# Seven wo tiles of 128 tokens and 448-column projection products in a cross-attention and expert kernel

## The diff under test

wo and all that follows it up to the scatter work on tiles of 128 tokens across batches: seven in place of eight. A batch's transposed output is written into the one or two tiles that its tokens belong to (`parts`), so the tile of index g (1 to 7) is made in the place of batch g, and the first pair has one wo product only. The tokens of the residual are loaded a second time, in tiles (`xt`). In chunks 0 to 2 of the pairs after the first, the high weights meet the high and the low tokens in one product of 448 columns, and each chunk takes both SC banks: ScalarE copies the second half to `pt`, VectorE adds the first into `qf`, and the split into high and low reads `qf`. In the first pair's first chunk the product with the late low weights comes last, one pair of weight splits comes after the first chunk's, and the first score maximum comes ahead of a subtraction of keys. At the end the order of the last logits, the transposes and the zeroing products is new.

```diff
+        def parts(g):
+            n = 16 * g
+            both = [(g - 1, 128 - n, 0, n), (g, 0, n, S - n)]
+            return [p for p in both if p[3]]
+        def pe_proj_wide(c):
+            w = c // 2
+            for h in range(2):
+                bank = SC[h]
+                m = 2 * (c % 2) + h
+                ms = slice(128 * m, 128 * m + 128)
+                for k in range(KT):
+                    nc.tensor.matmul(bank[:, 0:4 * S].rearrange("p (u t) -> p u t", u=2), wTh[w][:, k, ms], xb[:, k, :, :],
+                                     start=k == 0, stop=False)
+                    last = nc.tensor.matmul(bank[:, 0:2 * S], wTl[w][:, k, ms], xTh[:, k, :], start=False, stop=k == KT - 1)
+            last.then_inc(pj, 1)
...
# TensorE, body(p)
-                pe_proj(0, SC[0])
+                pe_proj_wide(0)
                 if p:
                     pe_prefix(pe, p - 1)
                 pe_attn(pe, B, 1, PJ[1])
                 pe_oT(pe, A, 0, T[1])
                 if p == 0:
                     pe_gw_mean(pe)
-                pe.wait_ge(expd, B + 1)
-                pe_proj(1, SC[1])
+                pe.wait_ge(pj_sum, 6 * p + 2)
+                pe_proj_wide(1)
                 pe_oT(pe, B, 1, T[2])
                 if p == 0:
                     pe.wait_ge(w_lo, 7)
-                pe_wo(pe, A, 0, PJ[0])
-                pe.wait_ge(pj_lo, 4 * p + 5)
-                pe_proj(2, SC[0])
+                if p:
+                    pe_wo(pe, A, 0, PJ[0])
+                pe.wait_ge(pj_sum, 6 * p + 4)
+                pe_proj_wide(2)
                 pe_wo(pe, B, 1, PJ[1])
-                pe_x2T(pe, A, 0, T[0])
-                pe.wait_ge(pj_lo, 4 * p + 6)
+                if p:
+                    pe_x2T(pe, A, 0, T[0])
+                pe.wait_ge(pj_sum, 6 * p + 6)
                 pe_proj(3, SC[1])
...
# TensorE, after the last pair
-            pe_logit(pe, NB - 2, 0)
-            pe_x2T_half(pe, 0, T[1])
-            pe_idle(T[2], 2)
-            pe_x2T_half(pe, 1, T[0])
+            pe_logit(pe, NB - 2, 0, (0, 1))
             pe.wait_ge(expd, NB)
             pe_open(SC[0])
+            pe_x2T_half(pe, 0, T[1])
+            pe_open(GB[0][0])
+            pe_x2T_half(pe, 1, T[0])
+            pe_open(SC[1])
+            pe_logit(pe, NB - 2, 0, (2, 3))
             pe_logit_last(pe)
-            pe_open(SC[1])
+            pe_open(GB[0][1])
...
-            for w in range(2):
-                pe_open(GB[0][w])
             pe_gu_first(pe)
...
# ScalarE
+            def half_pj(p, c):
+                act.wait_ge(pj, 4 * p + c + 1)
+                for h in range(2):
+                    copy(pt[:, h, :], SC[h][:, 2 * S:4 * S], pj_copy)
...
             def hi_o(g, a, bank):
                 act.wait_ge(o_T, g + 1)
-                copy(oTh[a][:, :, :], bank[:, 0:4 * S].rearrange("p (k t) -> p k t", k=4), o_hi)
+                if g > 2:
+                    act.wait_ge(wo_mm, g - 2)
+                v = bank[:, 0:4 * S].rearrange("p (k t) -> p k t", k=4)
+                for t, c, r, n in parts(g):
+                    ins = nc.scalar.activation(oTh[t % 3][:, :, c:c + n], v[:, :, r:r + n], ACT.Copy)
+                ins.then_inc(o_hi, 1)
...
                 if more:
+                    half_pj(p + 1, 0)
                     hi_c(A + 2, 0)
                     hi_pj(p + 1, 0, SC[0])
...
                 if more:
                     hi_o(A, 0, T[1])
+                    half_pj(p + 1, 1)
                     hi_c(A + 3, 1)
                     hi_pj(p + 1, 1, SC[1])
                 hi_o(B, 1, T[2])
                 if more:
+                    half_pj(p + 1, 2)
                     hi_v(A + 2, 0)
                     hi_pj(p + 1, 2, SC[0])
...
# VectorE
+            def sum_pj(p, c):
+                n = 2 * (3 * p - 3 + c)
+                dve.wait_ge(pj_lo, 4 * p + c)
+                for h in range(2):
+                    dve.wait_ge(pj_copy, n + h + 1)
+                    v.tensor_tensor(qf[:, h, :], SC[h][:, 0:2 * S], pt[:, h, :], ALU.add).then_inc(pj_sum, 1)
...
                 if p == 0:
                     norm_x(p + 1)
+                do_max(A, 0)
+                if p == 0:
                     lo_c(1, 1)
-                do_max(A, 0)
...
                 if more:
+                    sum_pj(p + 1, 0)
                     lo_c(A + 2, 0)
                     lo_pj(p + 1, 0, SC[0])
                 if p and more:
                     rows(p - 1)
                 if p == 0:
                     lo_w(3, 0)
                     lo_w(3, 1)
                     center()
...
                 lo_o(A, 0, T[1])
...
                 if more:
+                    sum_pj(p + 1, 1)
                     lo_c(A + 3, 1)
                     lo_pj(p + 1, 1, SC[1])
                 lo_o(B, 1, T[2])
-                x2_stats(A, 0, PJ[0])
+                if p:
+                    x2_stats(A, 0, PJ[0])
                 if more:
+                    sum_pj(p + 1, 2)
                     lo_pj(p + 1, 2, SC[0])
                 x2_stats(B, 1, PJ[1])
...
# DMA queue
+            for g in range(1, 5):
+                load_xt(g)
+            sp.wait_ge(x_norm, 4)
+            sp.dma_start(xb4[:, :, :], xv[:, 4:NB, :]).then_inc(x_in[3], 16)
```

More of the change, by code:

```diff
@@ L69, in build_kernel @@
         zero = sb("zero", [128, ZW], F32)
[L70 to L73, removed]
+        tri = sb("tri", [128, 128], BF16)
+        ones = sb("ones", [128, 128], BF16)
+        iota8 = sb("iota8", [128, NE], F32)
+        ebase = sb("ebase", [128, NE], F32)
         padid = sb("padid", [128, 2], F32)
         half = sb("half", [128, 8], F32)
-        minus = sb("minus", [S, 2], F32)
+        minus = sb("minus", [128, 2], F32)
         iotai = sb("iotai", [128, 24], I32)
-        most = sb("most", [S, 2], F32)
-        mosti = sb("mosti", [S, 2], I32)
-        filled = sb("filled", [S, 8], I32)
+        most = sb("most", [128, 2], F32)
+        mosti = sb("mosti", [128, 2], I32)
+        filled = sb("filled", [128, 8], I32)
         yidx = sb("yidx", [128, 2, 2], I32)
@@ L97, in build_kernel @@
         rinv = sb("rinv", [S, 2, 1], F32)
[L98 to L110, removed]
-        gwT = sb("gwT", [128, KT, NE], F32)
[L113 to L121, removed]
+        mx8 = sb("mx8", [128, 2, 8], F32)
+        ix8 = sb("ix8", [128, 2, 8], U32)
+        mask = sb("mask", [128, 2, 2, 8], F32)
+        mboth = sb("mboth", [128, 2, 8], BF16)
+        mnew = sb("mnew", [128, 8], BF16)
+        msum = sb("msum", [128, 2, 8], BF16)
+        row8 = sb("row8", [128, 2, 8], F32)
+        junk = sb("junk", [128, 2, 2, 8], F32)
+        rowf = sb("rowf", [128, 4], F32)
+        dl = sb("dl", [128, 2], F32)
+        el = sb("el", [128, 2], F32)
+        el1 = sb("el1", [128, 2], F32)
+        idx = sb("idx", [128, 4], I32)
+        gwT = sb("gwT", [128, KT, NE], F32)
+        iotar = sb("iotar", [128, CAP], F32)
+        away = sb("away", [128, 2], F32)
+        place = sb("place", [128, 2], F32)
+        iotari = at("iotari", [128, CAP], I32, top[0])
+        o_pick = top[0]
+        pick = [sb(f"pick{a}", [128, CAP], F32R) for a in range(2)]
+        pt = at("pt", [128, 2, 2 * S], F32, o_pick)
+        qf = sb("qf", [128, 2, 2 * S], F32)
+        mean = at("mean", [128, 128], F32, top[0])
+        xr = sb("xr", [128, 2, 2, RW], F32)
         o_w = top[0]
@@ L196, in build_kernel @@
         x_in = [sem(f"x_in{n}") for n in range(4)]
+        xt_in = [sem(f"xt_in{n}") for n in range(4)]
         w_in = [sem(f"w_in{n}") for n in range(8)]
@@ L278, in pe_proj_first, with part @@
             pe.wait_ge(x_hi, 2)
[L279 to L282, removed]
+            def part(m, w, t, last=False):
                 for k in range(KT):
[L284 to L287, removed]
-            pe.wait_ge(x_lo, 2)
[L289 to L294, removed]
+                    ins = nc.tensor.matmul(bank[:, m * 2 * S:(m + 1) * 2 * S], w[:, k, 128 * m:128 * m + 128],
+                                           t[:, k, :], start=False, stop=last and k == KT - 1)
+                return ins
+            pe.wait_ge(first_hi[0], 1)
+            part(0, wTh[0], xTh)
+            pe.wait_ge(first_lo, 1)
+            part(0, wTl[0], xTh)
+            pe.wait_ge(first_hi[1], 1)
+            part(1, wTh[0], xTh)
+            pe.wait_ge(x_lo, 2)
+            part(0, wTh[0], xTl)
+            part(1, wTh[0], xTl)
+            pe.wait_ge(first_lo, 2)
+            part(1, wTl[0], xTh, True).then_inc(pj, 1)
         def pe_vnew(a, bank):
@@ L339, in pe_wo @@
                     amid()
-                last = hl_matmul_k(bank[0:S, :], oTh[a][:, k, :], oTl[a][:, k, :], wTh[3][:, k, :], wTl[3][:, k, :], k, KT)
+                last = hl_matmul_k(bank[:, :], oTh[(g - 1) % 3][:, k, :], oTl[(g - 1) % 3][:, k, :], wTh[3][:, k, :], wTl[3][:, k, :], k, KT)
             last.then_inc(wo_mm, 1)
@@ L354, in pe_x2T, with pe_logit @@
         def pe_x2T(pe, g, a, bank):
-            pe.wait_ge(x2_ok, g + 1)
```

(58 more changed lines are left out.)

199 lines of the change are left out of this document (108 added, 91 removed).

## The computation

```python
x = x + xattn(layernorm(x), ctx, wq, wk, wv, wo)
x = x + ffn(layernorm(x), gate_weight, gate_up_proj, down_proj)

def xattn(x, ctx, wq, wk, wv, wo):
    q, k_new, v_new = x @ wq.T, x @ wk.T, x @ wv.T
    k, v = concat([ctx, k_new], 1), concat([ctx, v_new], 1)
    attn = softmax(q @ k.T * 512 ** -0.5)
    return (attn @ v) @ wo.T

def ffn(x, gate, gu, dn):                      # x as 896 tokens
    top_v, top_i = top_k(softmax(x @ gate.T), 2)
    w = top_v / top_v.sum(-1)                  # zero for the other experts
    return sum(w[:, e] * (silu(x @ g[e].T) * (x @ u[e].T)) @ dn[e].T for e in range(8))
```

## The kernel as it stood

| | before |
|---|---|
| median of 3 runs | 451.88 us (450.74 to 452.18) |
| profiled execution, its own time | 453.74 us |
| its span | 452.0 us |
| TensorE (PE) busy | 441.3 us, 98% |
| VectorE (DVE) busy | 345.4 us, 76% |
| ScalarE (ACT) busy | 252.0 us, 56% |
| share of TensorE in the chain that ended last | 93% |
| mean granted TensorE clock | 0.993 |

### One profiled run, no edit

The page is one execution under the profiler, slowest core; times in us unless marked ns, Lnnn a source line. Parts: engine busy times, 40 slices in busy tenths (PEclk is TensorE's granted clock), DMA queues, the critical chain, the costliest instruction groups (busy, mean ns, idle before and its releaser), DMA issues.

```text
span 452.0 us, 7158 instructions
## 1 busy us (share of the span) xinstructions
PE 441.3 (98%) x2530; PEld 374.8 (83%) x2530; DVE 345.4 (76%) x647; ACT 252.0 (56%) x412; POOL 99.5 (22%) x129
## 2 busy tenths in 40 slices
PE   7999999999999999999999999999999999999993
PEld 5978888888888788888888888888888888888882
DVE  5867556656645669998988988888898898898862
ACT  4567434524625566666566666656657557566530
POOL 6061071254418343003003003003003002002111
PEclk9999999999999989999999999999999999999998
DMA  8996994434545465966856856956956956855411
GB/s 268 352 262 187 285 218 140 128 66 139 198 111 231 143 212 156 369 209 186 260 183 189 279 158 202 278 157 210 259 174 196 259 195 192 256 203 167 92 48 52
DMA packets 26943, 88.92 MB, mean 197 GB/s; under 512 B 2592, under 2 KB 8736, under 8 KB 26912
## 3 DMA queue, kind: packets, MB, share of 16 engines
q1 hardware_dynamic: 23296, 80.13, 55.0%
q0 software_dynamic: 3616, 8.41, 8.3%
HBM read 74.07 MB, written 14.45 MB: 196 GB/s over the span
## 4 chain that ended last, share of the span: by engine, by line
PE 93%; DVE 2%; POOL 1%; ACT 1%; DMA 1%; issue 0%; POOLq 0%; DVEq 0%
PE T L417 13%; PE PJ L417 13%; PE PJ L418 7%; PE T L418 6%; PE SC L518 3%; PE SC L519 3%; PE SC L520 3%; PE T L249 3%; PE PJ L236 3%; PE PJ L238 3%; PE PJ L237 3%; PE SC L266 3%; PE SC L270 3%; PE SC L268 3%; PE R L518 2%; PE R L519 2%
## 5 line engine op out<-in xcount | busy, mean ns | idle before, releaser
L923 DVE TENSOR_TENSOR ul<-ng,uh 128x1536 fp32r<-128x1536 f32 x64 | 112.5, 1757 | 1.0
L669 ACT ACTIVATE uh<-ng 128x1536 fp32r<-128x1536 f32 x64 | 94.7, 1480 | 0.0
L417 PE MATMUL T<-eb,uh 128*128 128x512 f32 x248 | 88.8, 397 | 0.0
L417 PE MATMUL PJ<-eb,uh 128*128 128x512 f32 x248 | 88.7, 397 | 0.0
L418 PE MATMUL PJ<-eb,ul 128*128 128x256 f32 x248 | 69.7, 281 | 0.0
L418 PE MATMUL T<-eb,ul 128*128 128x256 f32 x248 | 69.6, 281 | 0.0
L1397 POOL DMA_INDIRECT out<-ys,yidx x14 | 24.7, 1764 | 173.5 <-ACT ys L846 171.4
L417 PEld LDWEIGHTS PJ<-eb,uh 128*128 128x128 f32 x248 | 46.6, 188 | 11.3
L417 PEld LDWEIGHTS T<-eb,uh 128*128 128x128 f32 x248 | 46.6, 188 | 11.2
L418 PEld LDWEIGHTS T<-eb,ul 128*128 128x128 f32 x248 | 46.8, 189 | 1.3
L418 PEld LDWEIGHTS PJ<-eb,ul 128*128 128x128 f32 x248 | 46.7, 188 | 1.3
(11 more groups left out here) (243 smaller groups left out, 925.1 us busy)
## 6 DMA issues: line engine op xcount, KB each, us to landing
ng<-in_units SPq DMA_DIRECT2D x64, 768.0 KB, 4.4
vs<-in_ctxn SPq DMA_DIRECT2D x8, 768.0 KB, 4.9
kTs<-in_ctxT SPq DMA_DIRECT2D x8, 750.0 KB, 5.0
slots<-zero SPq DMA_DIRECT2D x8, 514.0 KB, 12.2
xe<-slots SPq DMA_DIRECT2D x8, 514.0 KB, 4.4
wTs<-in_weights SPq DMA_DIRECT2D x8, 512.0 KB, 8.3
out<-x_all SPq DMA_DIRECT2D x8, 224.0 KB, 4.6
x_all<-in_x SPq DMA_DIRECT2D x1, 896.0 KB, 19.3
```

Source lines behind the costliest of these rows:

```text
L417: nc.tensor.matmul(o[:, :].rearrange("p (h s) -> p h s", h=2), wh, both[:, k, :, :], start=k == 0, stop=False)
L669: nc.scalar.activation(o, i, ACT.Copy).then_inc(s, 1)
L923: v.tensor_tensor(o, whole, hi.bitcast(F32), ALU.subtract).then_inc(s, 1)
```

## On the chip

The edit hardly moved the run time (-0.36%).

| | before | after |
|---|---|---|
| median of 22 runs each | 452.31 us (450.47 to 454.45) | 450.97 us (449.3 to 453.63) |
| ratio, 95% interval | | 0.9964 [0.9949, 0.9978] |
| profiled execution, its own time | 453.74 us | 451.6 us |
| its span | 452.0 us | 449.8 us |
| TensorE busy | 441.3 us, 98% | 437.4 us, 97% |

In this set of runs the change makes the kernel 0.36% faster, 1.6 us. That is in the direction forecast, but it is 1.6 us of the 3.9 that were forecast, and the time lies above the range of 446.0 to 450.4 us.

The account below looks back on a forecast made before the run. The prediction took TensorE to bound the attention stage. Savings of 6.2 us (3.9, 1.3 and about 1) less 2.3 us of waits and split operations gave 3.9 us net: 448.0 us, between 446.0 and 450.4.

Parts of the forecast that it names:

- What bounds the kernel: Attention stage, 40 to 60 us: TensorE busy all 20.00 us, so work leaving its list counts in full unless hand-overs make it wait.
- What goes: one wo product, its transposes and logits, 3.9 us: TensorE's attention-stage list: 12 wo matmuls 2.8 us, transposes 0.39, logits 0.74 leave; together 3.9 us saved.
- The projection chunks, 1.3 us in nine: Nine projection chunks: sixteen matmuls of 224 columns become eight of 448 at 0.205 us; 0.15 us saved a chunk.
- The first pair gives back about 2 us: First pair, no wo product between chunks 1 and 2: TensorE waits for VectorE's subtractions, an estimated 2 us lost.
- The first score maximum ahead of a 1.7 us subtraction and the filled gaps at the last logits are worth about 1 us more.: First score maximum moved earlier and gaps filled at the last logits: together about 1 us saved.
- Splitting each attention output's copy and subtraction costs about 0.3 us in the last pair.: Last pair, where TensorE waits for the attention output's copy and subtraction: splitting them costs about 0.3 us.
- The experts are unchanged.: Expert stage: the forecast put no gain or loss there.
- The rival in which VectorE and ScalarE hold up every chunk: 36 more operations delay each chunk 0.7 us, 6.3 in nine; 454.3 us; slower by over 0.3% had chance 0.07.

## Looking back

### Why the change brought 1.6 us and not 3.9

The main cause of the shortfall is the new order of zeroing products, transposes and logits between the last wo product and the experts: it was forecast to gain, and alone it makes the kernel before slower by 0.35%, 1.6 us. Some 0.55 us of that is time that the order itself adds; the rest is put down to TensorE's granted clock, which fell to half there more often and for longer. The order was shown as a cause by runs; the clock's share is argued from the clocks of many runs, and how much of the loss the order makes in the changed kernel itself is not settled. The second cause is a wait for the scatter in the last pair, 0.2 to 2 us by the execution. All else of the change did about what was forecast.

**What bounds the kernel.** The prediction said that TensorE bounds the attention stage, so that work that leaves its list counts in full. That held: TensorE makes 96% of the chain that ended last, and by 131 us the changed kernel was 3.98 us ahead. The net of 3.9 us that was forecast stood there in full; it was lost behind that point.

**What goes: one wo product, its transposes and logits, 3.9 us.** Held for the products, which still take 0.23 us each. What works on the tiles that are left was put at no extra cost, and has a little, since each has 128 token columns in place of 112: 16 logit products take 1.69 us where they took 1.49, so that two later pairs give back 0.2 us each, and four transposes 0.44 where they took 0.39.

**The projection chunks, 1.3 us in nine.** Held: a product of 448 columns was estimated at 0.205 us and takes 0.21, with the 224 columns behind it 0.31 where three took 0.33. Each chunk of the later pairs got 0.17 to 0.19 us shorter, which is about 1.6 us in nine. The forecast of 0.15 us a chunk doesn't quite follow from its own rounded figures (0.11 and 0.205 us give 0.12), but what was measured is above both.

**The first pair gives back about 2 us.** Held. TensorE waits 0.96 us for the sums and 0.84 us for the rest of the attention output, and with 224-column chunks in that pair the kernel is 1.93 us sooner at the end of the pair. But that mechanism doesn't explain the shortfall: it was in the sum already, and with it undone the ratio was 0.9992 [0.996, 1.0023], no gain that the runs could show.

**"The first score maximum ahead of a 1.7 us subtraction and the filled gaps at the last logits are worth about 1 us more."** This is the step that failed, in its second half. The first maximum did bring its share (the lead grows from 0.41 to 0.79 us there). The new order of the last logits is a loss, and it is the main cause of the shortfall. Put alone into the kernel before, it made that 0.35% slower: ratio 1.0035 [1.0011, 1.0058], 1.6 us. Taken out of the changed kernel with 224-column chunks in the first pair, it moved the ratio from 0.9992 [0.996, 1.0023] to 0.9931 [0.9905, 0.9957] on one chip. Taken out of the changed kernel as it stands, it left the ratio at 0.9966 [0.9944, 0.9989], where the changed kernel had 0.9964 and, a second time, 1.001, both on other chips; that comparison doesn't show a loss or its absence. The reason has two parts, which the lengths of the stretch from the last wo product to the first full expert product tell apart (ten traces of single executions, of kernels with either order):

| half clock in the stretch | old order | new order |
|---|---|---|
| none | 10.96 us | 11.5 us |
| about 3.4 us | 12.42 and 12.55 us | 12.96, 13.08 and 13.09 us |
| about 6.8 us | not seen | 14.57, 14.60 and 14.61 us |

At an equal half clock the new order takes 0.4 to 0.7 us more, and each 3.4 us of half clock cost about 1.5 us.

- The granted clock. The traces place the loss: behind the last wo product TensorE goes through logits of 8 columns, transposes and zeroing products, and a stretch at 0.50, the 1.2 GHz level, follows between 158 and 169 us. With the new order three traces had it for about 6.8 us, three for 3.4, and one not at all; with the old order two had it for 3.4 us and one not at all. In every one of the seven sets of runs with the new order (90 runs) the mean clock lies between 0.9891 and 0.9911; in every one of the five with the old order (95 runs, three sets of the kernel before and two of the changed kernel with the old order put back) between 0.9945 and 0.9960. The means also count a half clock at the end of the execution, where TensorE has nothing left to do: 1.8 to 5.5 us of it in the ten traces, 0.002 to 0.006 of the mean. So the 0.0045 between the two groups can't be turned into time as they stand. But a mean of 0.995 or more leaves no room for 3.4 us in the stretch beside such an end, and one of 0.988 or less asks for more than that: 16 of the 90 runs and 63 of the 95 had the first, 29 and 2 the second. The Trainium skill, "TensorE: Matmul & The Clock Gate", Part 1, "What's actually happening", says that the throttled state is the default and that activity releases it; the runs agree in so far as another order of TensorE's own products changed how often the clock fell, though the profile shows it busy for 2.00 of 2.00 us in most of the stretches at half clock.
- The gap that was filled was not the one that counted. The new order puts the second half of the older logits (0.54 us) and two zeroing products (0.32 each) in the gaps ahead of the last logits, where two short idle products (0.22 together) had stood. It takes two zeroing products (0.53) away from behind the pick (the product that picks the first expert's rows), where they had covered ScalarE's copy of the picked rows; there TensorE now waits 0.61 us and 0.14 more. Even with no half clock in either, the stretch took 11.5 us in the new order and 10.96 in the old one (the first row of the table; both kernels had 224-column chunks in the first pair).

The clock is not the whole shortfall. Of the changed kernel's first 22 runs the five with a mean clock of 0.995 or more had a median of 449.69 us, and such runs of the kernel before 451.77 to 452.08 in its three sets: a gain of 2.1 to 2.4 us, and not 3.9.

**"Splitting each attention output's copy and subtraction costs about 0.3 us in the last pair."** About right by itself, but it is not all that the last pair lost: from 131 us to the last wo product 0.7 us of the lead went in the first trace of the changed kernel, and 2.4 in the second. With the scatter of the second pair's rows left out the lead fell by 0.4 us there, which is the split copies and the dearer logits together. The missing term is the scatter. VectorE's second normalisation overwrites a buffer that the scatter of the pair before still reads; it waited 0 us before, 1.33 and 3.14 us in the two traces of the changed kernel, and 3.24 with the first pair's wait gone. The lead alone would not have made it wait: in the changed kernel the last scatter was issued 1.26 us earlier too, and had it taken no more than the slowest of the kernel before, 7.0 us, it would have landed at 128.9 us, ahead of the 130.27 at which VectorE was ready. It took 9.6 us, and 11.4 in the second trace; why was not tested. Six traces with that wait have the last wo product end 24.1 to 24.5 us behind that normalisation, wherever the lead stood upstream. With the normalisation moved later the last wo product ended at 155.78 us, with the scatter left out at 155.61, against 155.99 and 157.75: the wait is worth 0.2 to 2 us.

**"The experts are unchanged."** In code they are, and the stage took 280.7 us against 280.3 in the two traces. What changed is the stretch ahead of them, where 0.7 us of the lead went in the first trace of the changed kernel and 2.2 in the second.

**The rival in which VectorE and ScalarE hold up every chunk** fell: later pairs' chunks show no such wait, they each got 0.17 to 0.19 us shorter.

What stays open: how the new order lowers the clock; whether the one-row zeroing products, the idle fillers that are gone or the gap behind the pick lets the clock fall was not separated. A second comparison of the changed kernel gave 1.001 [0.999, 1.0031] where the first gave 0.9964 [0.9949, 0.9978]; the two intervals don't meet, so an interval of one set doesn't cover what differs from set to set. The traces show a longer wait for the scatter and a longer half clock in the second, and nothing else was found. The scatter's effect on the time was seen at marks in single traces, not in the ratios (0.9975 [0.9944, 1.0006] with the normalisation moved, 0.9966 [0.9942, 0.9991] without the scatter).

### What to carry to other kernels

When small products are moved about between two dense stages, look at the granted clock of many runs and not at the chain of one trace alone, and set aside what falls behind the last product: here a new order of a few zeroing products cost 0.35%, and in the trace of a single run it looked like a tidier list. A lead won upstream must be followed to the next buffer that comes free by a transfer: here the kernel was 4 us ahead at 131 us, and a scatter that took 9.6 us or more in place of 7.0 at most took back up to 2 us of it, so that an upstream repair was gone by the last wo product. The two edits that won together (0.9931) showed nothing clear one at a time: one alone measured 0.9992, the other 0.9966.

### What the runs showed of the hardware that was not expected

- The clock fell with TensorE busy in the profile: 0.50 for two stretches of 2 us in which TensorE was busy for 2.00 of 2.00 us, in the second trace of the changed kernel. Whether it falls and for how long differs from run to run of one kernel: the half clock behind the last wo product lasted 3.4 us in one trace of the changed kernel and 6.8 in another, and the mean clock ran from 0.983 to 0.997 in 22 runs of it.
- A scatter took a median of 5.7 us from issue to landing in the changed kernel; the slowest one between 60 and 170 us took 9.6 to 14.6 us in the traces that show the wait, and 7.0 us in the kernel before.
- While GpSimd worked through six subtractions of values (7.51 us from 132.23, about 1.25 us each), VectorE's routing operations on 2 to 16 elements a row took 1.19 and 1.31 us, as long as one of those subtractions, and the next one, at the end of them, 0.16. With the normalisation moved later, the subtractions began earlier and ended at 138.11 us, and the same operations took 0.15 to 0.17 us. The Trainium skill, "SBUF — State Buffer", "SBUF: two separate sides", says that VectorE with two inputs in SBUF and a GpSimd operation that reads SBUF contend for one pair of ports, which the one that starts first keeps for its whole instruction; these lengths agree.
